# A selective scan and a routed feed-forward layer on one core: products with C on VectorE, a shorter scan in four classes, three routing rounds, gates on pairs of tiles

## The chip, the cores and the metric

The kernel runs on one core of one Trainium2 chip. All arithmetic is float32. The metric is the device time of one execution in microseconds (us). Several executions of the same kernel were timed; their median is the number to beat, and one further execution was recorded by the hardware profiler.

The engines are called as in the profile: PE is TensorE (PEld its weight loads), DVE is VectorE, ACT is ScalarE, POOL is GpSimd, SP is the engine that only issues transfers here (SPq in the rows).

## The reference, cut to what matters

x has 4 sequences of 1024 positions with 128 features.

```python
h = layernorm(x)                                   # over the 128 features
x_dbl = h @ W_x                                    # 64 columns for delta, 16 for B, 16 for C
delta = softplus(x_dbl[..., :64] @ W_dt + b_dt)    # [b, l, d]
A = -exp(A_log)                                    # [d, 16 states]
dA = delta * A                                     # [b, l, d, n]
dA_cumsum = exp(reverse cumulative sum of dA over later positions)
xs = cumsum(delta * h * B * dA_cumsum, l) / (dA_cumsum + 1e-12)
y = sum over n of xs * C  +  h * D
x = x + y @ W_out + b_out
h = layernorm(x)
shared = silu(h @ sW1 + sb1) @ sW2 + sb2
gate = the two largest of 8 experts' sqrt(softplus(h @ routing_W.T + bias)), zero elsewhere
routed = sum over e of gate_e * (silu(h @ rW1_e + rb1_e) @ rW2_e + rb2_e)
x = x + shared + routed
```

Because of the 1e-12 in the quotient, and of a cumulative decay that underflows far from a sequence's end, only the last positions of each sequence get something from the scan; the rest of y is h * D. State n decays n+1 times as fast as the first, so it needs fewer positions. The inputs give `A = -(n + 1)`.

## The kernel before

**Units.** The 32 tiles of 128 positions are worked on as 8 units v = 0 to 7 of four tiles (512 positions, `HT`). The last two units (6 and 7) hold the last 256 positions of all four sequences: the tail. Only they depend on the scan. For units 0 to 5 the attention part is one matmul group with a centred `diag(D) W_out` (`attn_out`, L896), then `residual1` on DVE (L1178), the statistics of the second norm (`stats2`), the scaling by ACT (`scale2`, L614), four transposes by PE (`turn2`, L855) and ACT's copy back (`evac2`, L594).

**Feed-forward.** For each unit: `up(v, k)`, k = 0 to 4, is a 128x512 product on PE (L939; two experts each, k = 4 the shared one), `silu(v, k)` on ACT (L623), `gate(v, k)` on DVE (L1330) multiplies the four expert tiles by the gates spread over partitions (`gwide`), `down(v)` is 20 matmuls on PE (L954; each is two records in the trace), `residual2(v)` on DVE (L1335), `store(v)` on SP.

**Routing rounds.** The gates are computed in rounds of two units: `router` on PE (L928, for both units), `choose` on DVE (13 small instructions on 128x64, L1283 to L1305), `exponents` and `roots` on ACT, between which POOL does `softplus` (six instructions, L447 to L458), `settle` on DVE (L1321), `turn_gates` on PE (L868), `gates_out` on ACT (gTs, L594). Then SP writes the gates to memory (`gate_rows`, L314, and waits for the landing) and for each unit issues `widen(v)`: eight transfers that spread the eight gate rows over partitions (L323) and one of the rows themselves (L327). There are four rounds.

**The tail's scan.** `stats_tail`, `norm_tail`, `turn_tail` and `tail_out` make the normalised tail txT; `delta` and `states` are its products; `size` and `logarithm` on ACT and `positive` and `deltas` on DVE give delta (tdl) and its reverse sums (tsu). The B and C rows go to memory (`states_to_rows`, L340) and come back spread over all partitions, one transfer per state (L351). The states lie in five classes `(first state, number of states, positions)`. With B = 4 sequences a class has `4 * number * positions` elements per partition; the five have 1024, 1024, 128, 1024 and 1024, together 4224. For each class: `decay` (ACT, into fa), `restart` (POOL, a memset), `scan_inputs` (DVE, L1231, B times tw in fv), `scan` (DVE, L1238, from fa and fv into fv), `weight` (ACT, into fs), `weigh` (DVE, L1245, fv = (fs + 1) * fv), `weight_C` (POOL, L464, fv = fv * C), `sum_class` (DVE, L1262 and L1252), at the end `own` (DVE, L1274, adds h * D). C is loaded into fa, the buffer of the decays, so `spread_C(c)` on SP waits until the class has been scanned. Then `attn_out` of units 6 and 7 (L899), and their feed-forward.

**What sets the order.** Every engine has one queue, written out by hand as a list of calls; an instruction whose semaphore isn't there stops all that stand behind it on its engine, SP's transfers too. The order in which PE's transposes share one bank is a table (`TURNS`). ACT needs one of two function tables, and every `to_logs` (L649) and `to_silu` (L652) is a load. A general path behind a flag isn't run with these inputs: `far_enough` and `raise_flag` compare the slowest decay over each class's positions with -104.

## Time and profile before

| what | value |
|---|---|
| median of 3 runs | 166.64 us (163.6 to 167.9) |
| the profiled execution | 164.0 us, its span 162.1 us |
| DVE busy | 117.0 us (72%), 305 instructions |
| PE busy | 115.1 us (71%) |
| ACT busy | 88.8 us (55%) |
| POOL busy | 70.7 us (44%) |
| chain that ended last | DVE 22%, ACT 20%, PE 17%, DMA 12%, POOL 11%, issue 9%, SP queue 6% |

How to read it: the span is what the profiler's records cover, and 1.9 us of the execution lie outside. No engine is busy all the time and the chain passes through all of them, so the totals don't say what bounds the kernel; one has to go by stages. In the timeline's rows the columns are start (us), busy (us), engine, line, operation, output and inputs with shapes, count, and in brackets the idle time before with what ended it. Merged rows cover several instructions.

### The profile page before, as it was taken

The numbers are of one execution on the slowest core, as the hardware profiler recorded it, in microseconds if no ns is written. First come the engines' busy times: TensorE is split into PE (matmuls) and PEld (weight loads), VectorE is DVE, ScalarE is ACT, GpSimd is POOL, SyncE is SP. The second block draws the span as 40 slices with busy tenths as digits, with TensorE's granted clock in tenths as the row PEclk, the third lists the DMA queues.
The fourth block names the chain that finished last, engine by engine and source line by source line (L and its number), as shares of the span: only waits on it lengthen the run. The fifth ranks groups of instructions, "written<-read, shape, count | busy, mean of one in ns | idle before, by whom it ended". The sixth has DMA issues, their size and how long they took to land.

```text
span 162.1 us, 2146 instructions
## 1 busy us (share of the span) xinstructions
PE 115.1 (71%) x589; PEld 77.4 (48%) x589; DVE 117.0 (72%) x305; ACT 88.8 (55%) x154; POOL 70.7 (44%) x103
## 2 busy tenths in 40 slices
PE   0494996885999986592890008697978998967590
PEld 0474453431477365251510005691975773938490
DVE  0689984737989995999999979999866562062710
ACT  3315999998993986975489060007061999210000
POOL 5889588050318919359709995060050320000000
PEclk9999999999999999876558555569999999999999
DMA  4996000016552683000799764000365600265721
GB/s 132 384 387 222 2 0 6 0 35 194 197 170 77 236 155 71 8 0 0 115 288 254 170 207 145 21 0 0 99 177 191 194 6 2 71 215 169 234 82 38
DMA packets 17697, 20.08 MB, mean 124 GB/s; under 512 B 2672, under 2 KB 10672, under 8 KB 17680
## 3 DMA queue, kind: packets, MB, share of 16 engines
q1 hardware_dynamic: 17168, 19.33, 40.3%
q10 hardware_dynamic: 512, 0.56, 1.2%
q8 instruction: 7, 0.11, 0.3%
q14 instruction: 10, 0.08, 0.2%
HBM read 17.40 MB, written 2.47 MB: 123 GB/s over the span
## 4 chain that ended last, share of the span: by engine, by line
DVE 22%; ACT 20%; PE 17%; DMA 12%; POOL 11%; issue 9%; SPq 6%; DVEq 0%; ACTq 0%; POOLq 0%
PE bank L939 7%; PE bank L954 6%; DVE gt L1330 5%; ACT gt L623 5%; SPq L323 5%; ACT L649 5%; DMA fa<-states_row 4%; ACT L652 3%; DMA xa<-in_x 3%; ACT xn L614 3%; DVE fv L1238 3%; DVE ysum L1262 2%; POOL lgd L450 2%; DVE st L1120 2%; POOL ra L433 2%
## 5 line engine op out<-in xcount | busy, mean ns | idle before, releaser
L939 PE MATMUL bank<-xT,centred 128*128 128x512 f32 (+1 forms) x80 | 45.6, 678 | 5.9 <-ACT gt L623 3.1
L954 PE MATMUL bank<-w,gt 128*128 128x128 f32 (+1 forms) x320 | 42.2, 293 | 6.6 <-DVE yo L1335 3.2
L954 PEld LDWEIGHTS bank<-w,gt 128*128 128x128 f32 (+1 forms) x320 | 40.6, 206 | 11.5 <-DVE yo L1335 5.2
L623 ACT ACTIVATE gt<-bank,ffn 128x512 f32<-128x512 f32 (+1 forms) x40 | 26.0, 682 | 24.0 <-PE bank L954 11.8
L1330 DVE TENSOR_TENSOR gt<-gt,gwide 128x512 f32<-128x512 f32 x32 | 25.6, 824 | 15.7 <-DMA gwide<-gates_row 15.5
L939 PEld LDWEIGHTS bank<-xT,centred 128*128 128x128 f32 (+1 forms) x80 | 12.7, 194 | 22.1 <-issue 13.1
L414 POOL TENSOR_TENSOR rs<-rs,mhalf 128x4 f32<-128x4 f32 x14 | 16.5, 1179 | 1.1
L412 POOL TENSOR_TENSOR rs<-mv,epsv 128x4 f32<-128x4 f32 x14 | 4.1, 290 | 27.2 <-DVE mv L1124 27.1
L614 ACT ACTIVATE xn<-ra,rs 128x128 f32<-128x128 f32 x32 | 10.2, 390 | 9.2 <-POOL rs L414 9.2
L464 POOL TENSOR_TENSOR fv<-fv,fa 128x1024 f32<-128x1024 f32 (+1 forms) x5 | 10.2, 2054 | 10.9 <-DVE fv L1245 5.8
L652 ACT ACT_TABLE_LOAD x10 | 12.8, 1283 | 0.2
L649 ACT ACT_TABLE_LOAD x10 | 12.8, 1283 | 0.2
L1238 DVE TENSOR_TENSOR_SCAN fv<-fa,fv 128x1024 f32<-128x1024 f32 (+1 forms) x5 | 11.2, 2257 | 0.0
L928 PEld LDWEIGHTS bank<-centred,xT 128*128 128x128 f32 x64 | 9.0, 212 | 4.3 <-ACT xT L594 2.7
L868 PE MATMUL bank<-ident,gval 128*64 128x128 f32 x4 | 1.3, 316 | 12.9 <-DVE gval L1321 12.9
L433 POOL TENSOR_TENSOR ra<-xa,first 128x512 f32<-128x512 f32 x8 | 10.3, 1288 | 0.0
L855 PE MATMUL bank<-ident,xn 128*128 128x128 f32 x32 | 5.5, 298 | 6.5 <-ACT xn L614 5.6
L928 PE MATMUL bank<-centred,xT 128*128 128x8 f32 x64 | 8.9, 266 | 0.8 <-ACT xT L594 0.8
L1178 DVE SCALAR_TENSOR_TENSOR ra<-bank,rs,ra 128x128 f32<-128x128 f32 x24 | 6.7, 342 | 3.1 <-issue 2.5
L855 PEld LDWEIGHTS bank<-ident,xn 128*128 128x128 f32 x32 | 3.9, 151 | 9.6 <-ACT xn L614 5.2
L896 PE MATMUL bank<-cwout,fs 128*128 128x128 f32 x48 | 7.3, 305 | 0.5 <-DVE cwout L1134 0.5
L896 PEld LDWEIGHTS bank<-cwout,fs 128*128 128x128 f32 x48 | 6.6, 214 | 2.1 <-issue 2.1
(110 smaller groups left out, 157.3 us busy)
## 6 DMA issues: line engine op xcount, KB each, us to landing
gwide<-gates_row SPq DMA_DIRECT2D x64, 128.0 KB, 3.0
xa<-in_x SPq DMA_DIRECT2D x8, 256.0 KB, 6.0
out<-yo SPq DMA_DIRECT2D x16, 128.0 KB, 2.2
fs<-in_xT SPq DMA_DIRECT2D x6, 256.0 KB, 6.4
fv<-states_row SPq DMA_DIRECT2D x9, 64.0 KB, 2.8
fa<-states_row SPq DMA_DIRECT2D x9, 64.0 KB, 2.8
fv<-states_row SPq DMA_DIRECT2D x1, 512.0 KB, 4.7
fv<-states_row SPq DMA_DIRECT2D x4, 128.0 KB, 4.5
```

Of the source, the lines that this page charges most:

```text
L414: pool.tensor_tensor(rs, rs, mhalf[:, 0:n], ALU.pow).then_inc(ready, 1)
L433: pool.tensor_tensor(unit(ra, u), unit(xa, u), bout[:, :].unsqueeze(1).to_broadcast([P, TH, P]), ALU.add).then_inc(res_init, 1)
L614: op = act.activation(xn2[:, v % 2, t, :], unit(ra, v)[:, t, :], ACT.Copy, scale=rs2[:, v % 2, t:t + 1])
L623: act.activation(gt[0:n, v % SLOTS, k, :], bank[0:n, 2 + j % 3, :], ACT.Silu, bias=b1[0:n, k:k + 1]).then_inc(f_silu, 1)
L649: act.preload_act_table_set("natural_log_exp_and_others")
L652: act.preload_act_table_set("silu_and_others")
L896: mm = pe.matmul(dst, xT1[:, u, P * t:P * t + P], cwout[:, :], start=True, stop=True)
L928: mm = pe.matmul(bank[:, 7, at + E * t:at + E * t + E], xT2[:, v % FEATS, P * t:P * t + P], rwT, start=True, stop=True)
L939: pe.matmul(bank[0:m, 2 + j % 3, :], w1[:, P * k:P * k + m], xT2[:, v % FEATS, :], start=True, stop=True).then_inc(f_up, 1)
L954: mm = pe.matmul(bank[:, down_bank(v, t), P * t:P * t + P], gt[0:n, v % SLOTS, k, P * t:P * t + P], w2[0:n, k, :], start=(k == order[0]), ...
L1238: dve.tensor_tensor_scan(flat(fv, c), flat(fa, c), flat(fv, c), 0.0, ALU.mult, ALU.add)\
L1330: dve.tensor_tensor(g, g, gwide[:, v % 2, k, :], ALU.mult).then_inc(f_g, 1)
```

## The change

1. **C in a buffer of its own.** A new buffer `fc` takes C. `spread_C` no longer waits for the scans, only for `t_dl`. `weigh` becomes fs = (fs + 1) * fc, which doesn't need the scan; the new `product` on DVE is fv = fv * fs, one instruction per class; `weight_C` on POOL is gone.
2. **Fewer positions, four classes**: 192, 2x112, 4x56 and 9x32 positions; 768, 896, 896 and 1152 elements per partition, together 3712.
3. **Sums.** yT is a buffer of its own. ACT fills it with h * D (`skip`), `own` is gone, and `sum_class` adds the states of a class by halving instead of by a reduction. `positive` moves from DVE to ACT (a Relu in `size`).
4. **Three routing rounds**, of units 0 to 2, 3 to 5, and 6 and 7.
5. **Gates on pairs**: `gate` multiplies two tiles (128x1024) at once, 16 instructions instead of 32; it waits for four transfers of `widen` instead of two.
6. **The order of every queue is written anew**, with 9 `to_logs` and 9 `to_silu` instead of 10 and 10.

```diff
-CLASSES = [(0, 1, 256), (1, 2, 128), (15, 1, 32), (3, 4, 64), (7, 8, 32)]
-SCANS = (0, 3, 1, 2, 4)
+CLASSES = [(0, 1, 192), (1, 2, 112), (3, 4, 56), (7, 9, 32)]
+SCANS = (0, 2, 1, 3)
...
-ROUND = 2 * TH
+ROUNDS = ((0, 1, 2), (3, 4, 5), (6, 7), (8, 9, 10), (11, 12, 13), (14, 15))
+ROUND = TH * max(len(r) for r in ROUNDS)
...
+        yT = sb("yT", [P, B, TAIL])
+        fc = sb("fc", [P, total])
...
-        TURNS = [("second", 0), ("second", 1), ("second", 2), ("gates", 0), ("tail", 0), ("tail", 1),
+        TURNS = [("second", 0), ("second", 1), ("second", 2), ("tail", 0), ("tail", 1), ("gates", 0),
...
             def widen(v):
-                past(sp, f_g, NB * (v - 1))
+                past(sp, f_g, 2 * (v - 1))
                 for e in range(E):
...
-                      .then_inc(f_wide[v % 2][e // EB], 16)
+                      .then_inc(f_wide[v % 2][e // (2 * EB)], 16)
...
             def spread_C(c):
-                sp.wait_ge(t_h, SCANS.index(c) + 1)
-                over_partitions(fa, c, N, C_in[c])
+                sp.wait_ge(t_dl, 2)
+                over_partitions(fc, c, N, C_in[c])
...
-            def weight_C(c):
-
-                pool.wait_ge(t_zc, SCANS.index(c) + 1)
-                pool.wait_ge(C_in[c], 16 * CLASSES[c][1])
-                pool.tensor_tensor(flat(fv, c), flat(fv, c), flat(fa, c), ALU.mult).then_inc(t_yc, 1)
...
+                act.activation(half_of(tre, k).rearrange("p b w -> p (b w)"), bank[:, out_bank("delta", k), :], ACT.Relu,
+                               bias=bdt[:, :]).then_inc(t_re, 1)
...
+            def skip(k):
+                act.wait_ge(turn_read, turn_no("tail", k))
...
+                act.activation(yT[:, :, :].rearrange("p b w -> p (b w)")[:, n * k:n * (k + 1)],
+                               txT[:, TH * k:TH * (k + 1), :].rearrange("p t q -> p (t q)"), ACT.Copy,
+                               scale=dcol[:, :]).then_inc(t_skip, 1)
...
             def weigh(c):
 
-                dve.wait_ge(t_h, SCANS.index(c) + 1)
-                dve.wait_ge(t_s, c + 1)
-                dve.scalar_tensor_tensor(out=flat(fv, c), in0=flat(fs, c), scalar=1.0, in1=flat(fv, c),
-                                         op0=ALU.add, op1=ALU.mult).then_inc(t_zc, 1)
+                dve.wait_ge(t_s, c + 1)
+                dve.wait_ge(C_in[c], 16 * CLASSES[c][1])
+                dve.scalar_tensor_tensor(out=flat(fs, c), in0=flat(fs, c), scalar=1.0, in1=flat(fc, c),
+                                         op0=ALU.add, op1=ALU.mult).then_inc(t_zc, 1)
+
+            def product(c):
+
+                dve.wait_ge(t_h, SCANS.index(c) + 1)
+                dve.wait_ge(t_zc, c + 1)
+                dve.tensor_tensor(flat(fv, c), flat(fv, c), flat(fs, c), ALU.mult).then_inc(t_yc, 1)
...
             def sum_class(c):
 
+                dve.wait_ge(t_skip, 2)
                 dve.wait_ge(t_yc, SCANS.index(c) + 1)
...
+                n = ns
+                while n > 1:
+                    h = n // 2
+                    add(v[:, 0:h], v[:, 0:h], v[:, n - h:n])
+                    n -= h
+                last = yT[:, :, TAIL - w:TAIL]
+                dve.tensor_tensor(last, last, v[:, 0], ALU.add).then_inc(t_own, 1)
...
-            def gate(v, *ks):
-                for k in ks:
-                    dve.wait_ge(f_wide[v % 2][k], 16 * EB * (v // 2 + 1))
-                    dve.wait_ge(f_silu, NK * v + k + 1)
-                    g = gt[:, v % SLOTS, k, :]
-                    dve.tensor_tensor(g, g, gwide[:, v % 2, k, :], ALU.mult).then_inc(f_g, 1)
+            def gate(v, *halves):
+                for h in halves:
+                    ks = slice(2 * h, 2 * h + 2)
+                    dve.wait_ge(f_wide[v % 2][h], 16 * 2 * EB * (v // 2 + 1))
+                    dve.wait_ge(f_silu, NK * v + 2 * h + 2)
+                    g = gt[:, v % SLOTS, ks, :]
+                    dve.tensor_tensor(g, g, gwide[:, v % 2, ks, :], ALU.mult).then_inc(f_g, 1)
```

In the rows of order below, each line is an instruction (or a run of equal ones) with its line number in the kernel that it belongs to. The first place is SP's queue from the first round's gates on, up to the transfers of B (fv) and C. Before:

```order
L314 DMA gates_row<-gTs 64x128
L323 DMA gwide<-gates_row 64x512 x8
L327 DMA gt<-gates_row 8x512
L323 DMA gwide<-gates_row 64x512 x8
L327 DMA gt<-gates_row 8x512
L340 DMA states_row<-rows 32x1024
L340 DMA states_row<-rows 32x4x128
L340 DMA states_row<-rows 32x4x64
L340 DMA states_row<-rows 32x4x32
L351 DMA fv<-states_row 128x128 x8
L351 DMA fv<-states_row 128x1024
```

And now, from the last of the B and C rows written to memory on (L337 is the row transfer of `widen`, L361 the spreading of B into fv and of C into fc):

```order
L350 DMA states_row<-rows 32x4x32
L333 DMA gwide<-gates_row 64x512 x8
L337 DMA gt<-gates_row 8x512
L361 DMA fc<-states_row 128x768
L361 DMA fv<-states_row 128x448 x2
L361 DMA fv<-states_row 128x768
L361 DMA fc<-states_row 128x128 x9
L361 DMA fc<-states_row 128x448 x2
L361 DMA fv<-states_row 128x128 x9
L361 DMA fv<-states_row 128x224 x4
```

The rows of B and C are written ahead of unit 1's gates instead of behind them, and 12 of the 16 transfers of C stand among the 16 of B, where before all of C came after the scans.

The second place is the end of the scan on DVE. Before (the last two rows are the sum of h * D and unit 2's residual):

```order
L1245 SCALAR_TENSOR_TENSOR fv<-fs,fv 128x1024
L1330 TENSOR_TENSOR gt<-gt,gwide 128x512 x2
L1252 TENSOR_TENSOR fv<-fv 128x4x32
L1252 TENSOR_TENSOR fv<-fv 128x4x128 x2
L1262 TENSOR_REDUCE ysum<-fv 128x4x32
L1252 TENSOR_TENSOR fv<-fv,ysum 128x4x32
L1274 SCALAR_TENSOR_TENSOR fv<-txT,first,fv 128x1024
L1335 TENSOR_TENSOR yo<-ra,bank 128x512
```

And now (L1236 is `weigh`, L1243 `product`, L1229 the scan, L1249 and L1265 the sums, L1329 unit 2's residual, L1324 the pair gates of unit 3):

```order
L1236 SCALAR_TENSOR_TENSOR fs<-fs,fc 128x1152
L1243 TENSOR_TENSOR fv<-fv,fs 128x896
L1249 TENSOR_TENSOR fv<-fv 128x448
L1265 TENSOR_TENSOR yT<-yT,fv 128x4x112
L1229 SCALAR_TENSOR_TENSOR fv<-fa,fv 128x1152
L1243 TENSOR_TENSOR fv<-fv,fs 128x1152
L1249 TENSOR_TENSOR fv<-fv 128x512
L1249 TENSOR_TENSOR fv<-fv 128x256
L1249 TENSOR_TENSOR fv<-fv 128x128 x2
L1265 TENSOR_TENSOR yT<-yT,fv 128x4x32
L1329 TENSOR_TENSOR yo<-ra,bank 128x512
L1324 TENSOR_TENSOR gt<-gt,gwide 128x1024 x2
```

The last class's scan now follows most of the other classes' work and is followed at once by its product and its sums; no gates stand between them.

## Rows read from the trace of the kernel before

**Rows 1.** Windows: us; busy (x) of PE PEld DVE ACT POOL; PEclk, DMA, GB/s

```profile
76.40:99.50 23.10, 10.66 (x25) 4.97 (x24) 21.47 (x26) 12.69 (x19) 17.21 (x11) 0.57 0.78 195
99.50:113.80 14.30, 10.74 (x44) 8.00 (x43) 14.06 (x17) 3.21 (x5) 3.19 (x2) 0.68 0.09 24
127.40:162.10 34.70, 25.96 (x175) 20.37 (x174) 13.31 (x30) 11.80 (x19) 2.21 (x6) 1.00 0.34 108
```

**Rows 2.** Timeline of DVE, scan stage

```profile
70.44 1.19 DVE L1231 TENSOR_TENSOR fv<-fv,tw 128x1024 f32<-128x1024 f32 x1
71.56 2.28 DVE L1238 TENSOR_TENSOR_SCAN fv<-fa,fv 128x1024 f32<-128x1024 f32 x1
...
78.31 4.00 DVE L1238 TENSOR_TENSOR_SCAN fv<-fa,fv 128x1024 f32<-128x1024 f32 x1
...
85.55 4.42 DVE L1245 SCALAR_TENSOR_TENSOR fv<-fs,fv 128x1024 f32<-128x1024 f32 x2
...
96.71 2.85 DVE L1330 TENSOR_TENSOR gt<-gt,gwide 128x512 f32<-128x512 f32 x1
...
103.92 1.22 DVE L1245 SCALAR_TENSOR_TENSOR fv<-fs,fv 128x1024 f32<-128x1024 f32 x1
105.06 3.44 DVE L1330 TENSOR_TENSOR gt<-gt,gwide 128x512 f32<-128x512 f32 x2
...
112.48 1.28 DVE L1274 SCALAR_TENSOR_TENSOR fv<-txT,first,fv 128x1024 f32<-128x1024 f32 x1
```

**Rows 3.** Timeline of POOL, scan stage

```profile
77.26 2.90 POOL L439 TENSOR_TENSOR fs<-tsu,aval 128x1024 f32<-128x1024 f32 x1
85.32 2.39 POOL L464 TENSOR_TENSOR fv<-fv,fa 128x1024 f32<-128x1024 f32 x1 [5.16 <-DMA fa<-states_row]
...
94.36 4.65 POOL L464 TENSOR_TENSOR fv<-fv,fa 128x1024 f32<-128x1024 f32 x2
...
105.22 2.73 POOL L464 TENSOR_TENSOR fv<-fv,fa 128x1024 f32<-128x1024 f32 x1 [4.93 <-DVE fv L1245]
```

**Rows 4.** Timeline of ACT: the first silu, the gates of round 0

```profile
17.21 0.69 ACT L623 ACTIVATE gt<-bank,ffn 128x512 f32<-128x512 f32 x1
...
32.48 0.25 ACT L594 COPY gTs<-bank 64x128 f32<-64x128 f32 x1
```

**Rows 5.** Timeline of SP's queue

```profile
34.58 4.93 SPq L323 DMA_DIRECT2D gwide<-gates_row  x8
39.56 0.53 SPq L327 DMA_DIRECT2D gt<-gates_row  x1
...
45.62 1.74 SPq L340 DMA_DIRECT2D states_row<-rows  x4
48.76 7.46 SPq L351 DMA_DIRECT2D fv<-states_row  x16
```

**Rows 6.** Groups of instructions by line and form: busy, mean ns, idle before

```profile
L1262 DVE TENSOR_REDUCE ysum<-fv 128x256 f32<-128x1024 f32 x1 | 1.9, 1939 | 0.0
...
L652 ACT ACT_TABLE_LOAD x10 | 12.8, 1283 | 0.2
```

**Rows 7.** Transfers by issue: KB each, median us to landing

```profile
fv<-states_row SPq DMA_DIRECT2D x4, 128.0 KB, 4.5
fv<-states_row SPq DMA_DIRECT2D x2, 256.0 KB, 7.4
```

**Rows 8.** Timeline of PE and DVE after the scan

```profile
102.86 6.54 PE L954 MATMUL bank<-w,gt 128*128 128x128 f32 x32 [2.12 <-DVE gt L1330]
...
115.71 4.63 PE L954 MATMUL bank<-w,gt 128*128 128x128 f32 x40
...
127.40 0.22 DVE L1283 TENSOR_TENSOR lg<-bank,ffn 128x64 f32<-128x64 f32 x1 [1.46 <-PE bank L928]
...
130.51 0.36 DVE L1283 TENSOR_TENSOR oh<-oh 128x64 f32<-128x64 f32 x1
...
158.06 0.42 DVE L1343 TENSOR_TENSOR yo<-ra,bank 128x256 f32<-128x256 f32 x1 [1.74 <-PE bank L954]
```

More of the change, by code:

```diff
@@ new lines, in choose @@
+                most(top, logits, r_pick, done + 1)
+                small(ALU.is_equal, one, logits, over_experts(top), r_pick, done + 2)
+                small(ALU.mult, two_of, one, ramps, r_pick, done + 3)
+                most(place, two_of, r_pick, done + 4)
+                small(ALU.is_equal, one, ramps, over_experts(place), r_pick, done + 5)
+                dve.scalar_tensor_tensor(out=others, in0=one, scalar=TAKEN,
+                                         in1=logits, op0=ALU.mult, op1=ALU.add).then_inc(r_pick, 1)
@@ L1379, in _ @@
+            scan(0)
+            scan_inputs(1)
+            weigh(1)
+            product(0)
+            stats2(5)
+            scan_inputs(2)
+            raise_flag()
+            residual2(1)
+            scan_inputs(3)
+            scan(2)
+            scan(1)
+            gate(2, 0, 1)
             choose(1)
[L1380 to L1383 removed]
+            weigh(2)
+            product(2)
+            sum_class(0)
             settle(1)
[L1385 removed]
@@ L1386, in _ @@
[L1386 to L1405 removed]
+            sum_class(2)
```

555 lines of the change are left out of this document (245 added, 310 removed).

## The prediction

> **What bounds the kernel now.** I read the windows by stage first. From 76 to 114 us DVE is busy 21.47 of 23.10 us and 14.06 of 14.30 us, while PE has 10.66 and 10.74 us of work and is granted 0.57 and 0.68 of its clock [rows 1]. So in the middle the work of PE and ACT waits for DVE. The timeline then shows what DVE's busy time is made of [rows 2]: a scan of 1024 elements is 2.28 us at 71.56 but 4.00 us at 78.31; two `weigh` take 4.42 us at 85.55, where one takes 1.22 at 103.92; a single gate takes 2.85 us at 96.71. POOL's rows for the same moments explain each one [rows 3]: its product of 77.26 ends at 80.16, and 80.16 + 2.2 is the scan's end, 82.31; its product of 85.32 ends at 87.71, and two `weigh` of 1.15 from there end at 90.0; its two products from 94.36 end at 99.01, and the gate ends at 99.56; its product of 105.22 ends at 107.95, beside two gates that take 3.44. These busy times are waiting on POOL: 4.00 - 2.28 = 1.7, 4.42 - 2.3 = 2.1, 2.85 - 0.65 = 2.2 and 3.44 - 1.3 = 2.1, in all 8.1 us. The views of the queues add why C is late: the buffer of C is that of the decays, so the first product on POOL waited 5.16 us for its transfer [rows 3]. The scan's last step ends at 112.48 + 1.28 = 113.76 [rows 2]; the logits of units 6 and 7 are there at 127.40, and from there to the end of the span it is 34.7 us [rows 1, 8]. This last part is a chain: routing, one landing, then the transfers of two units, then `down`.
>
> I place the new queues along these durations, with five stations: the first round's gates, the last transfer of B, the end of the scan, the logits of unit 7, the end.
>
> **Station 1, the first gates: +7.3 us.** Before, the first silu starts at 17.21 and the first gates are copied at 32.48 [rows 4]. Now `scale2(1)` stands on ACT ahead of `evac2(0)`, and waits for unit 1's norm; POOL has it at about 16.0 (its list puts `with_bias(2)` ahead of it), so unit 0's features are out at 17.9, the table at 19.2 (1.28 for a load [rows 6]), the first silu at 19.5. The round needs three units. Six more silus at 0.65, two copies, one scaling follow, to 27.5; PE ends the three routers at 28.6; 13 small instructions are 130.87 - 127.40 = 3.5 us at 64 elements [rows 8], about 3.7 at 96. `roots(0)` stands behind `size(0)`: table at 35.3, three activations 2.0, two roots 0.5, so the gates are settled at 38.1; `scale2(3)`, 1.3, stands ahead of the copy: 40.0. At nothing I cost `positive` (now 0.65 on ACT, inside that 2.0) and one of the two table loads saved, 1.28 each, since ACT waits later anyway.
>
> **Station 2, the last of B: 73.2.** From the copy it is 1.85 us to the first of `widen`'s issues (32.73 to 34.58), and 5.45 for its eight issues with the gap and the row transfer [rows 4, 5]: 42.0 and 47.4. The rows of B and C: 1.74 and 1.4 to their landing (47.36 to 48.76 [rows 5]), 50.6. `widen(1)`: 56.0. Then 12 transfers of C and 16 of B stand in a row, at 7.46 / 16 = 0.466 us each [rows 5]: 13.05, so 69.05. Before, B was all issued at 56.2. What waits behind them is `widen(2)`, and on DVE the gates of unit 2; they are due at 80 and it lands at 77. The landing of a transfer of this size is between 4.5 and 7.4 us from issue [rows 7]; near the lower end, as these are of 112 KB, the last of B is there at about 73.2. So DVE, which now has everything up to the first scan and the first product done at 69.5 and a norm to 70.7, idles some 2.5 us. A bound on this term: 8.0 for every landing instead of 4.1 would make it 77.
>
> The Trainium skill, page "DMA: Bandwidth & Descriptors", section "Latency and other measured facts", speaks against this part: an access to HBM costs 0.2 us on average and 2 us at high load, and is most of a transfer's fixed cost. Putting 3.3 MB of C and B into 13 us is such a load, and by the page these landings would be up to 1.8 us longer than lone ones. The medians between 4.5 and 7.4 us were measured under a load of half that, so the trace leaves it open.
>
> **Station 3, the scan's end: 101.0 instead of 113.8.** DVE's queue from `scan_inputs(2)` on, in elements times the rows' rates (1.19 us per 1024 for a product, 1.14 for `weigh`, 2.2 for a scan [rows 2], 0.62 for a gate tile or an add of 512, 0.3 to 0.35 for adds of 128 to 224). `scan_inputs(2)`, flag, residual of unit 1, `scan_inputs(3)`: 1.05 + 0.4 + 0.6 + 1.33. Two scans of 896: 3.86. Pair gates of unit 2: 2.4. `choose(1)`: 3.7. `weigh(2)`, `product(2)`: 2.1. `sum_class(0)` 0.9, `settle(1)` 0.3, `sum_class(2)` 1.4. `weigh(3)` 1.33, `product(1)` 1.04, `sum_class(1)` 1.35. Scan of 1152 2.5, its product 1.35, its sums 2.1. Together 27.7, hence 100.9. By parts against before: the products cost DVE 3712 x 1.16 ns = 4.3, shorter classes save 512 elements in three passes, 2.3; `own` is gone, 1.28; halving replaces two reductions of 1.94 each [rows 6] and five adds, 7.5 with `own` to 5.8; the fourth round's `choose` is gone, 3.5, partly before this stretch; the waiting on POOL is gone, 8.1, as POOL has after about 64 only memsets, norms and two `softplus`; C is no longer awaited. Two more things must not be late. `roots(1)` is at 89.7 (ACT waits from 79 to 83 for `choose(1)`, and PE with it), and `settle(1)` stands in DVE's queue at 89.4: equal. If POOL's `softplus(1)` is slowed again it is late by 1 us.
>
> **Pair gates: nothing.** A pair is 1.2 us, two tiles 1.24 to 1.3; what it costs is the wait for four transfers instead of two, 1.2 us at the first pair of a unit, seen only where DVE waits for them, in the last two units; there the second pair decides, and that is no later.
>
> **Station 4, the logits of unit 7: 116.6 instead of 127.4.** The residual of unit 6 came 1.25 us after the scan's end; now unit 2's residual and the pair gates of unit 3 stand ahead, 0.7 + 2.4. So its statistics start at 105.1 instead of 115.74, and the chain from them is the same one of 11.5 us.
>
> **Station 5, the end: 34.7 us behind, as before.** The rounds' chain is the same. `turn_gates(2)` stands behind `down(4)` and two `up`, and the copy behind five silus: 9 to 9.5 us from the logits, where it was 9.8. SP then has no store between the two `widen` (0.9 us earlier), but `residual2(6)` now stands behind the last gates, and `down_last` needs its bank: about 1 later. These cancel. 116.6 + 34.7 = 151.3.
>
> **PE's clock: +2.0.** Before, PE was at 0.57 and 0.68 until 113.8 [rows 1], and a `down` at that level takes 6.54 x 40 / 32 = 8.2 us instead of 4.6 [rows 8]. PE pauses in the new order too, at 80 to 86 and 99 to 101. Unit 3's `down` at 104 is now on the path to the transposes of unit 6; at the low level it costs 3.6 more. Bounds are 0 and 3.6 for one `down`, 7 if unit 4's is slow as well; I take 2.0. The span is then 153.3, and the execution 155.2 with the 1.9 outside.
>
> This is against 164.0 of the profiled execution: -8.8. The runs spread from 163.6 to 167.9 with a median of 166.64, so the same step from the median would be 157.8, and a median that is close to the profiled execution 155.2. I say 155.5, its own range 151.5 to 160.
>
> **Rivals.** *Greater gain.* The first round's delay is an estimate of many short steps, and the clock may cost nothing: 2.0 and 2.5 us less, 151. For it: PE is busy from 91 on. Against it: every hand placement leaves out small waits.
>
> *The clock stays low to the end of the round.* Both `down` and some seven `up` at twice the time, between 104 and 124: 3.6 + 3.6 less what lies beside the routing, +5, so 160.5. For it: 0.57 for 23 us with PE half busy [rows 1]. Against it: unit 2's `down` and steady work precede it.
>
> *The transfers come late.* All landings 4 us later, and as `widen(2)` stands behind them unit 2's gates too: 155.2 + 4 + 3 for the round behind = 162.
>
> *The burst and the clock together* leave the change within 2% of none: 155.2 + 7 + 3 = 165.
>
> *Slower.* The 8.1 us are work and not waiting: that is, DVE is slow in this stretch by its own access, whatever POOL does. Then the products' 4.3 us come on top, the delay of the first gates is carried through (7.3), and what is saved is 2.3 + 1.7 + 3.5. The scan's end is at 113.8 + 4.3 + 7.3 - 7.5 = 117.9 and the execution takes 164.0 + 4.1 + 2 of the post-scan order = 170. It decides when a scan of about 900 elements takes over 3 us with POOL idle. Against it: each of the four long instructions ends where POOL's end and its own short duration put it. The Trainium skill, page "SBUF — State Buffer", section "SBUF: two separate sides", says that the port pair of the two engines is an exclusive lock held for a whole instruction, so that a DVE instruction with two SBUF inputs blocks fully; by that rule the lost time goes with POOL's products, and this rival would have no chance at all. I leave it one for the carried delay.
>
> **How the numbers follow.** Forecast 155.5: 0.50. Greater gain 151: 0.14. Clock 160.5: 0.15. Late transfers 162: 0.10. Both 165: 0.06. Slower 170: 0.05. 2% of 166.64 is 3.3 us, so faster means below 163.3, and slower above 170.0. About what a measurement can tell is that 2%, given the runs' spread. Faster: 0.50 + 0.14 + 0.15 + most of 0.10 = 0.86; same 0.10; slower 0.04. The range that holds 8 in 10 goes from 149.5 to 163.
>
> **What would show it right or wrong.** Right: gTs is first copied near 40; the last B transfer is issued near 69; no DVE instruction of the scan takes twice the time of its size while POOL is idle; the last add of yT ends near 101; the logits of unit 7 are read near 116.6; from there 35 us remain. Wrong: the copy well before or behind 40; DVE idle over 5 us ahead of the last `scan_inputs`; a low granted clock beyond 110; DVE waiting for `roots(1)`; or the last stretch longer than 37 us, with `down_last` waiting for `residual2(6)`.

## The result and the profile after

| what | before | after |
|---|---|---|
| median of the runs | 166.49 us (163.6 to 168.4, 10 runs) | 154.2 us (151.5 to 155.3, 10 runs) |
| ratio | 1 | 0.9245, 95% interval 0.914 to 0.935 |
| the profiled execution | 164.0 us, span 162.1 | 150.25 us, span 148.4 |
| DVE busy | 117.0 us | 101.7 us, 275 instructions |
| PE, ACT, POOL busy | 115.1, 88.8, 70.7 us | 110.0, 85.5, 51.9 us |

Faster by 7.5% in the median; 155.5 was forecast. The executions of after fall into a shorter kind (150.25 to 152.0, four of twelve) and a longer one (152.7 to 155.3, eight), so where two kernels are less than 5 us apart their shorter executions are compared as well. All twelve lie under the fastest execution of before, 163.6. The profiled execution of after is of the shorter kind and lies 4 us under the median. Its mean granted clock is 0.943, and most of the runs without a profile had 0.89 to 0.92. What that means is below, under PE's clock.

The windows of the two stages of [rows 1], and of the tail from the logits of unit 7 on (columns as there):

```profile
76.40:99.50 23.10, 12.80 (x51) 8.34 (x50) 21.96 (x35) 9.53 (x15) 2.60 (x6) 0.70 0.34 96
99.50:113.80 14.30, 12.50 (x86) 9.94 (x86) 9.71 (x25) 6.23 (x14) 4.20 (x4) 1.00 0.52 161
114.10:148.40 34.30, 26.55 (x177) 20.51 (x176) 12.94 (x25) 9.45 (x18) 2.10 (x6) 1.00 0.32 97
```

From 76 to 99.5 DVE is as full as before (21.96 of 23.10 us). From 99.5 on it is busy 9.71 us of 14.30, and PE has 12.50 us of work there, all of it at the high clock level. The stations, in DVE's timeline (after's lines: L1222 `scan_inputs`, L1229 scan, L1324 pair gates, L1265 the sums into yT, L1116 statistics, L1270 logits):

```profile
55.62 3.25 DVE L1324 TENSOR_TENSOR gt<-gt,gwide 128x1024 f32<-128x1024 f32 x2
...
61.17 2.89 DVE L1222 TENSOR_TENSOR fv<-fv,tw 128x768 f32<-128x768 f32 x1
64.10 1.76 DVE L1229 TENSOR_TENSOR_SCAN fv<-fa,fv 128x768 f32<-128x768 f32 x1
...
71.64 1.09 DVE L1222 TENSOR_TENSOR fv<-fv,tw 128x896 f32<-128x896 f32 x1 [1.74 <-DMA fv<-states_row]
...
74.89 3.92 DVE L1229 TENSOR_TENSOR_SCAN fv<-fa,fv 128x896 f32<-128x896 f32 x2
78.74 2.32 DVE L1324 TENSOR_TENSOR gt<-gt,gwide 128x1024 f32<-128x1024 f32 x2
...
99.45 0.29 DVE L1265 TENSOR_TENSOR yT<-yT,fv 128x128 f32<-128x128 f32 x1
...
103.36 0.87 DVE L1116 BATCH_NORM_STATS2 st<-ra 128x6 f32<-128x128 f32 x4
...
114.10 0.23 DVE L1270 TENSOR_TENSOR lg<-bank,ffn 128x64 f32<-128x64 f32 x1 [4.72 <-issue]
```

And the first gates on ACT, the transfers of C and B on SP's queue, and the last `down` on PE:

```profile
37.83 0.24 ACT L588 COPY gTs<-bank 96x128 f32<-96x128 f32 x1
```

```profile
53.63 0.35 SPq L361 DMA_DIRECT2D fc<-states_row  x1
54.02 1.38 SPq L361 DMA_DIRECT2D fv<-states_row  x3
55.44 5.79 SPq L361 DMA_DIRECT2D fc<-states_row  x11
61.27 7.33 SPq L361 DMA_DIRECT2D fv<-states_row  x13
```

The reader sees two scans of 896 at 1.96 us each, where a scan of 1024 beside POOL was 4.00 [rows 2]; the last sum done at 99.74 instead of 113.76; and, ahead of the first scan, places where POOL still holds DVE: two pair gates at 55.62 take 3.25 us, where they take 2.32 at 78.74, and `scan_inputs(0)` at 61.17 takes 2.89, where it takes 0.95 in the trace of the kernel with spread_C(3) late. POOL's other products are still in the change, `many_weights` (L439 in the kernel before) among them, and stand ahead of the scans now.

### The profile page after: what moved, and what is told of

Its sections match the earlier page's. It is cut to its first block, busy times and chain, and to the rows that moved or that the text cites. A ratio compares the mean times of both kernels' runs of the same rounds, so it can differ in the third digit from the quotient of the medians.

```text
span 148.4 us, 2066 instructions
## 1 busy us (share of the span) xinstructions
PE 110.0 (74%) x588; PEld 74.3 (50%) x588; DVE 101.7 (68%) x275; ACT 85.5 (58%) x148; POOL 51.9 (35%) x91
## 4 chain that ended last, share of the span: by engine, by line
SPq 23%; PE 17%; DVE 16%; ACT 14%; issue 11%; DMA 10%; POOL 5%; POOLq 0%; DVEq 0%; ACTq 0%
SPq L333 12%; SPq L361 9%; PE bank L939 6%; PE bank L954 6%; DVE fv L1229 3%; ACT gt L618 3%; ACT L647 3%; DMA gwide<-gates_row 2%; DVE fv L1249 2%; DMA fv<-states_row 2%; DMA gates_row<-gTs 2%; DMA first<-in_w_first 2%; POOL rs L420 2%; ACT L644 2%; PE bank L928 2%
## 5 line engine op out<-in xcount | busy, mean ns | idle before, releaser
L939 PE MATMUL bank<-xT,centred 128*128 128x512 f32 (+1 forms) x80 | 43.9, 657 | 12.9 <-ACT gt L618 12.9
L954 PEld LDWEIGHTS bank<-w,gt 128*128 128x128 f32 (+1 forms) x320 | 38.9, 200 | 10.7 <-issue 4.2
L954 PE MATMUL bank<-w,gt 128*128 128x128 f32 (+1 forms) x320 | 40.4, 285 | 5.2 <-DVE yo L1329 2.7
L1324 DVE TENSOR_TENSOR gt<-gt,gwide 128x1024 f32<-128x1024 f32 x16 | 20.0, 1273 | 14.7 <-DMA gwide<-gates_row 14.7
L420 POOL TENSOR_TENSOR rs<-rs,mhalf 128x4 f32<-128x4 f32 x14 | 15.2, 1082 | 1.1
L644 ACT ACT_TABLE_LOAD x9 | 11.5, 1283 | 0.2
L647 ACT ACT_TABLE_LOAD x9 | 11.5, 1283 | 0.2
L439 POOL TENSOR_TENSOR ra<-xa,first 128x512 f32<-128x512 f32 x8 | 9.0, 1130 | 0.0
L1229 DVE TENSOR_TENSOR_SCAN fv<-fa,fv 128x896 f32<-128x896 f32 (+2 forms) x4 | 8.2, 2076 | 0.1
L1329 DVE TENSOR_TENSOR yo<-ra,bank 128x512 f32<-128x512 f32 x7 | 4.8, 681 | 4.4 <-PE bank L954 4.4
L1222 DVE TENSOR_TENSOR fv<-fv,tw 128x896 f32<-128x896 f32 (+2 forms) x4 | 6.4, 1598 | 1.7 <-DMA fv<-states_row 1.7
L1116 DVE BATCH_NORM_STATS2 st<-ra 128x6 f32<-128x128 f32 x32 | 6.9, 278 | 0.1
```

The lines of the kernel that those rows point to most:

```text
L420: pool.tensor_tensor(rs, rs, mhalf[:, 0:n], ALU.pow).then_inc(ready, 1)
L644: act.preload_act_table_set("natural_log_exp_and_others")
L647: act.preload_act_table_set("silu_and_others")
L939: pe.matmul(bank[0:m, 2 + j % 3, :], w1[:, P * k:P * k + m], xT2[:, v % FEATS, :], start=True, stop=True).then_inc(f_up, 1)
L954: mm = pe.matmul(bank[:, down_bank(v, t), P * t:P * t + P], gt[0:n, v % SLOTS, k, P * t:P * t + P], w2[0:n, k, :], start=(k == order[0]), ...
L1229: dve.tensor_tensor_scan(flat(fv, c), flat(fa, c), flat(fv, c), 0.0, ALU.mult, ALU.add)\
```

## Experiments: the change built up in the old order

Four kernels start from the kernel before and keep its order, four rounds, `own` and single gates. Because fc needs room in SBUF and takes over the buffer of `positive`'s result, the classes are shortened in all four (256, 2x112, 32, 4x56 and 8x32 positions, 3968 elements). No run here has fc together with the full 4224 elements, so that the change's second part is needed for the first is not shown by a run.

**The positions alone.**

```diff
-CLASSES = [(0, 1, 256), (1, 2, 128), (15, 1, 32), (3, 4, 64), (7, 8, 32)]
+CLASSES = [(0, 1, 256), (1, 2, 112), (15, 1, 32), (3, 4, 56), (7, 8, 32)]
+        fx = sb("fx", [P, B * TAIL])
-        tre = per_seq(cut(fs, UA * HT, B * TAIL))
+        tre = per_seq(cut(fx, 0, B * TAIL))
```

> The kernel before with shorter classes alone (256, 2x112, 4x56 and the two of 32 positions; 3968 elements instead of 4224; the delta buffer that shared the end of fs gets its own place). Theory A, that DVE's time in the scan stage is in good part waiting for POOL's products: three DVE passes and one POOL pass over 256 elements fewer, some 1.2 us on DVE, so 1 to 2 us less than before. Theory B, that the shorter scan is the main part of the gain: 4 us or more.

165.35 us, ratio 0.9785 (0.973 to 0.985). The medians are 1.1 us apart, as theory A has it; the three shorter executions (162.3 to 163.6) lie some 3.5 us under before. So the runs don't decide between the two theories. The trace does better: from the first scan to the last sum it is 39.6 us, where it was 42.2 before.

**C's buffer as well**, the products still on POOL.

```diff
             def spread_C(c):
-                sp.wait_ge(t_h, SCANS.index(c) + 1)
-                over_partitions(fa, c, N, C_in[c])
+                sp.wait_ge(t_dl, 2)
+                over_partitions(fc, c, N, C_in[c])
```

> As a0, and C in a buffer of its own, loaded in the old order behind B (all of C but the last class ahead of unit 2's gates), still multiplied on POOL. Theory A: the 5.2 us wait of POOL for C goes, but POOL's products still stop DVE's scans; 2 to 4 us less than a0. Theory C, that late C was the whole loss: 6 us or more less than a0.

163.49 us, 0.9755 (0.967 to 0.984): no difference from the kernel without the buffer can be told, and neither theory's amount came. POOL's wait for C is gone in the trace, but from the first scan to the last sum it is 39.3 us instead of 39.6. Freeing C from the decays' buffer is worth next to nothing while POOL's products stay.

**The products on DVE as well.**

```diff
-                pool.tensor_tensor(flat(fv, c), flat(fv, c), flat(fc, c), ALU.mult).then_inc(t_yc, 1)
...
-                dve.scalar_tensor_tensor(out=flat(fv, c), in0=flat(fs, c), scalar=1.0, in1=flat(fv, c),
+                dve.scalar_tensor_tensor(out=flat(fs, c), in0=flat(fs, c), scalar=1.0, in1=flat(fc, c),
...
+                dve.tensor_tensor(flat(fv, c), flat(fv, c), flat(fs, c), ALU.mult).then_inc(t_yc, 1)
```

> As a1, with the products on DVE instead of POOL (weigh makes (fs+1)*C, then one product per class), all in the old order. Theory A: DVE gets 4 us more work but no instruction of it takes twice its time any more; 3 us or more less than a1. Theory C, DVE bound by its work: 2 to 4 us more than a1.

162.53 us, 0.9723 (0.967 to 0.977). This is the core of the forecast, and beside its neighbour it gives 1 us in the median, which is not clear of the runs' spread; the expected 3 us or more did not come. The groups of DVE's instructions up to the last sum show why. Before, the gates, the scans, `weigh`, `settle` and one instruction of `choose`:

```profile
L1330 DVE TENSOR_TENSOR gt<-gt,gwide 128x512 f32<-128x512 f32 x16 | 14.6, 957 | 0.0
L1238 DVE TENSOR_TENSOR_SCAN fv<-fa,fv 128x1024 f32<-128x1024 f32 (+1 forms) x5 | 11.2, 2257 | 0.0
L1245 DVE SCALAR_TENSOR_TENSOR fv<-fs,fv 128x1024 f32<-128x1024 f32 (+1 forms) x5 | 7.4, 1493 | 0.0
...
L1321 DVE TENSOR_TENSOR gval<-oh,gact 128x64 f32<-128x64 f32 x3 | 2.7, 901 | 6.4 <-ACT gact L646 6.4
...
L1283 DVE TENSOR_TENSOR oh<-lg,m 128x64 f32<-128x64 f32 x3 | 2.1, 699 | 0.1
```

and with the products on DVE:

```profile
L1323 DVE TENSOR_TENSOR gt<-gt,gwide 128x512 f32<-128x512 f32 x16 | 10.1, 680 | 0.0
L1228 DVE TENSOR_TENSOR_SCAN fv<-fa,fv 128x1024 f32<-128x1024 f32 (+2 forms) x5 | 8.9, 1800 | 0.0
...
L1239 DVE TENSOR_TENSOR fv<-fv,fs 128x1024 f32<-128x1024 f32 (+2 forms) x5 | 6.5, 1292 | 0.5
L1235 DVE SCALAR_TENSOR_TENSOR fs<-fs,fc 128x1024 f32<-128x1024 f32 (+2 forms) x5 | 5.3, 1057 | 0.0
...
L1276 DVE TENSOR_TENSOR oh<-lg,m 128x64 f32<-128x64 f32 x3 | 2.1, 701 | 0.1
...
L1314 DVE TENSOR_TENSOR gval<-oh,gact 128x64 f32<-128x64 f32 x3 | 1.2, 385 | 5.7 <-ACT gact L636 5.7
```

The same 16 gates cost 4.5 us less, the scans 2.3, `weigh` 2.1 and `settle` 1.5 (a part of the scans' and `weigh`'s is the 6% fewer elements, about 1.1 us). So some 8 to 9 us of waiting on POOL did go, as forecast, and 6.5 us of products came in its place (1.5 of them a wait on POOL again, below). `choose` did not change: what holds it are POOL's other products (`tw`, `with_bias`, `many_weights`), which stay. `many_weights` also explains one row of the 8.1. The scan of 4.00 in [rows 2] stood beside it and not beside a product with C, and with the products on DVE it holds the first of them instead:

```profile
81.25 2.76 DVE L1239 TENSOR_TENSOR fv<-fv,fs 128x1024 f32<-128x1024 f32 x1
```

What the steps are worth can't be read from the moment of the last sum alone. In two of these traces the first gates are copied about 3 us late, since PE ran partly at the low clock level between 10 and 20 us (0.83 granted, where the other three show 1.00). So it is read from the first scan on:

| kernel | first gates copied | first scan starts | last sum ends | from scan to sum |
|---|---|---|---|---|
| before | 32.48 | 71.56 | 113.76 | 42.2 |
| positions alone | 34.98 | 73.67 | 113.31 | 39.6 |
| C's buffer | 32.69 | 71.83 | 111.10 | 39.3 |
| products on DVE | 35.43 | 74.57 | 111.71 | 37.1 |
| gates behind (next) | 32.18 | 70.87 | 105.53 | 34.7 |

The products alone give 2.1 us in this stretch, the three steps together 5.1, and not 8.

**Unit 3's gates behind the last sum.**

```diff
-            gate(3, 0, 1)
             weigh(4)
-            gate(3, 2, 3)
...
             own()
             residual2(2)
+            gate(3, 0, 1, 2, 3)
...
-            store(2)
             widen(4)
             widen(5)
+            store(2)
```

> The kernel before with C's buffer, the shorter classes and the products on DVE (the run at 162.5), and of the new order one thing alone: unit 3's four gates stand behind own and unit 2's residual, and SP's store(2) behind widen(4) and widen(5). Before, own ended at 111.7, residual1(6) then waited 1.6 us for PE and unit 4's and 5's gates for 3 us of transfers. If the new order's gain comes from work taken out from ahead of the last sum, it ends at 109.1, and the run takes 1.5 to 2.5 us less, 160.5. Rival: the order behind the last sum gives it all back (gates stand ahead of unit 6's statistics instead), then 162.5 again.

163.77 us in the median (160.4 to 164.5, 4 runs), before 166.16. The expected 160.5 came in one run of four (160.43), and against the shorter executions of the kernel without this edit (161.7 to 162.5) it is 1.3 us or more shorter, about as expected; one run is thin evidence. In the trace `own` does end early, at 105.5 instead of 111.7. Of this 2.5 us are the moved gates; the other 3.7 lie ahead of the first scan, where the earlier trace had lost time to the low clock, and are no gain of the edit. The statistics of unit 6 start at 109.17 instead of 114.60. Yet the span is 161.8, against 162.0, as this trace loses its time later: from the statistics to the logits of unit 7 it is 16.8 us, where it was 11.7 in both the kernel before and the one with the products on DVE. The place is in PE's timeline. After a pause of 2.35 us PE works at the low level, 1.2 GHz, on the very stretch that everything waits for:

```profile
116.29 2.07 PE L929 MATMUL bank<-xT,centred 128*128 128x512 f32 x2 [2.35 <-ACT xT L584]
118.16 1.71 PE L918 MATMUL bank<-centred,xT 128*128 128x8 f32 x8
119.72 2.05 PE L929 MATMUL bank<-xT,centred 128*128 128x512 f32 x2
```

Two `up` matmuls take 2.05 us here; in the kernel before the same take 1.10, after a pause of 1.41. From 115 to 130 the granted clock is 0.54. No run here takes the pause away, so that the pause brings the low level is read from this and not shown. Neither the theory nor its rival had named this. It is the forecast's rival of the low clock, in another kernel than the one it was written for.

The DVE busy time up to the last sum adds the steps up (windows from 0 to that moment, in order: before, products on DVE, gates behind, the change; DVE is the third pair):

```profile
0.00:113.76 113.76, 76.97 (x328) 46.77 (x328) 95.22 (x251) 72.23 (x124) 66.01 (x93) 0.85 0.43 124
```

```profile
0.00:111.71 111.71, 77.38 (x328) 46.64 (x328) 90.18 (x256) 71.81 (x124) 54.05 (x88) 0.88 0.43 124
```

```profile
0.00:105.53 105.53, 74.48 (x328) 44.49 (x328) 87.69 (x252) 71.85 (x124) 53.38 (x88) 0.89 0.50 141
```

```profile
0.00:99.74 99.74, 70.67 (x325) 43.56 (x325) 79.24 (x226) 69.54 (x117) 45.61 (x81) 0.91 0.45 140
```

The busy time of DVE falls by 5.0, 2.5 and 8.5 us, the idle time is 18.5, 21.5, 17.8 and 20.5 us, the second of them with the 3 us lost to the clock at the start. The last 8.5 are the rest of the change, read from the groups: the instructions of `choose` take 7.1 us instead of 12.3, `positive` is gone (1.5), the sums take 5.6 instead of 7.1, and the last 256 elements less and the cheaper products some 3, with some 3 us or more given back (instructions early on that now meet POOL, such as those of `far_enough`, 2.1 us for 0.8). So `choose` is the largest part of this last step. Of its 5.2 us only 1.6 are the round fewer (two rounds of 96 elements ahead of the last sum instead of three of 64); 3.6 are three instructions of the second round, which POOL's products with two SBUF inputs (`tw`, `with_bias`, `many_weights`) held at 50 to 56 us in the old order. No experiment takes the three rounds, the sums, `positive` or the new order apart from each other: these parts are read from DVE's busy time alone.

## Experiments: parts taken out of the change, or put on top

**The products back on POOL**, in the new order, fc kept.

```diff
             def product(c):
-                dve.wait_ge(t_h, SCANS.index(c) + 1)
...
-                dve.tensor_tensor(flat(fv, c), flat(fv, c), flat(fs, c), ALU.mult).then_inc(t_yc, 1)
+                pool.wait_ge(t_h, SCANS.index(c) + 1)
...
+                pool.tensor_tensor(flat(fv, c), flat(fv, c), flat(fs, c), ALU.mult).then_inc(t_yc, 1)
```

> The kernel after with its four products on POOL instead of DVE, softplus of round 1 behind the first. Theory A: DVE's scans and weighs beside a product wait for it, and the sums wait for POOL's slower products (2.4 us per 1024 instead of 1.2); the last sum ends 4 us or more later than at 99.7 and the execution takes 4 us or more longer than after. Theory C: DVE has 4.3 us less to do, the last sum ends 2 us earlier or at the same time.

159.22 us, 0.9465 (0.940 to 0.953): 5 us slower than the change in the median, some 6 between the shorter executions (157.3 and 158.2 against 150.25 to 152.0). Between the last scan and its sums DVE now waits for POOL, and two adds of 448, 1.05 us in the change, take 2.85:

```profile
91.99 2.85 DVE L1253 TENSOR_TENSOR fv<-fv 128x448 f32<-128x448 f32 x2
...
97.89 2.56 DVE L1239 TENSOR_TENSOR_SCAN fv<-fa,fv 128x1152 f32<-128x1152 f32 x1
103.24 1.80 DVE L1253 TENSOR_TENSOR fv<-fv 128x512 f32<-128x512 f32 x4 [2.79 <-POOL fv L470]
```

From the first scan to the last sum it is 38.7 us instead of 35.6; another 2.4 stand already at the first gates' copy, which is the clock (below), and 2.3 come behind the last sum (16.7 us to the logits instead of 14.4; the granted clock there is 0.85). The products on DVE are worth 2.1 us from the first scan to the last sum in the old order and 3.1 in the new one, where DVE has little else to do while it waits for a class's product.

**Does POOL hold DVE?** Two products on POOL that nothing uses, first placed behind `restart(3)`:

```diff
+            for i in range(2):
+                pool.tensor_tensor(tab[...], mask[...], mask[...], ALU.mult).then_inc(idle_c, 1)
+                pool.wait_ge(idle_c, i + 1)
             softplus(1)
```

> The kernel after with two extra products of 128x1024 on POOL, from and to buffers that nobody uses then, in POOL's idle time behind the last restart (from 71.4 us). If a POOL product stops DVE's instructions with two SBUF inputs (theory A), DVE's instructions there wait 2 to 2.4 us for each, and the last sum comes 3 to 4.8 us later. If the two only share bandwidth or not at all: under 1 us.

155.62 us, 0.9395 (0.932 to 0.947). The run is longer by what the theory said, but the trace doesn't bear the theory out, so it is inconclusive: the products ran while DVE waited for a transfer and read from PSUM, and held only one `scan_inputs` (2.07 us instead of 1.34); the last sum was 3.8 us late, 3.0 of them already at `scan_inputs(2)`, which waited for its transfer of B (unit 0's `down` had run partly at the low level, 5.69 us for 34 matmuls instead of 4.06). So they were placed again, behind a wait for `scan_inputs(3)` in the kernel with spread_C(3) late (further down):

```diff
+            pool.wait_ge(t_v, 4)
             for i in range(2):
```

> The kernel of the run with spread_C(3) late, and two idle products of 128x1024 on POOL (tab = mask * mask, used by nothing) that start when scan_inputs(3) is done, so beside the two scans of 896 elements and unit 2's pair gates, which took 3.92 and 2.32 us alone (6.2 together). A POOL product of 1024 takes 2.3 us alone. Theory (an instruction of DVE with two inputs from SBUF and one of POOL exclude each other): DVE's four instructions and POOL's two take turns and end after 6.2 + 2 x 2.3 = 10.8 us at most, at least 9; one scan shows 3.5 to 4.3 us; the last sum comes 3 to 4.5 us later than 98.8. Rival (they share, and DVE is slow by its own access): the scans stay near 1.95 each, the four take 6.2 to 7 us, and the last sum does not move.

DVE and POOL in that run:

```profile
75.55 5.58 DVE L1235 TENSOR_TENSOR_SCAN fv<-fa,fv 128x896 f32<-128x896 f32 x2
81.05 3.98 DVE L1330 TENSOR_TENSOR gt<-gt,gwide 128x1024 f32<-128x1024 f32 x2
```

```profile
75.70 7.11 POOL L559 TENSOR_TENSOR tab<-mask 128x1024 f32<-128x1024 f32 x2 [0.99 <-DVE fv L1228]
```

5.58 - 3.92 and 3.98 - 2.32 are both 1.66 us. Each product of POOL costs DVE 1.66, and POOL pays too: 7.11 for what it did in 4.59 in the run above. (3.92 and 2.32 are these instructions beside an idle POOL.) The four DVE instructions take 9.5 us, as expected, and nothing of the rival is left. From the first scan to the last sum it is 37.1 us instead of 33.8, twice 1.66 more. The median is 156.98, where the kernel without the two products had 149.74 on another chip; the one execution of the shorter kind, 151.91, is 1.7 us or more above that kernel's (148.9 to 150.2). The rest of the gap between the medians goes, by this trace, with the clock (below): it is low at the start and at the last `down`.

**Single gates again**, in the new order.

```diff
-                    ks = slice(2 * h, 2 * h + 2)
-                    dve.wait_ge(f_wide[v % 2][h], 16 * 2 * EB * (v // 2 + 1))
+                for k in [2 * h + i for h in halves for i in range(2)]:
+                    dve.wait_ge(f_wide[v % 2][k], 16 * EB * (v // 2 + 1))
```

> The kernel after with the gates on single tiles as before: 32 instructions of 128x512, each waiting for two transfers. As forecast, pairs are worth nothing: within 1 us of after. The rival, that half the instructions saves DVE time in the scan stage: 1.5 us or more longer than after.

152.94 us, 0.9211 (0.912 to 0.931): no difference from the change can be told. The median is 1.3 us lower, the shortest execution (152.0) 1.8 higher, so the runs alone don't rule out the rival's 1.5 us. The trace does: four single gates take 2.46 to 2.49 us, two pairs 2.32 to 2.35. Beside POOL the pairs have an edge: four singles took 4.89 us where two pairs take 3.25.

**Fewer positions still.**

```diff
-CLASSES = [(0, 1, 192), (1, 2, 112), (3, 4, 56), (7, 9, 32)]
+CLASSES = [(0, 1, 176), (1, 2, 96), (3, 4, 48), (7, 9, 28)]
```

> The kernel after with still fewer positions: 176, 2x96, 4x48, 9x28, so 3248 elements instead of 3712. If the stretch from the last B to the last sum is DVE's work alone, the last sum comes 464 x (1.16 + 1.14 + 1.16 + 2.2) ns = 2.6 us earlier, less what lies ahead of the last B; the execution 2 to 2.6 us shorter. If another queue bounds it (roots of round 1, PE): under 1 us.

152.64 us, 0.9209 (0.909 to 0.933). The profiled execution takes 148.52, 1.7 us under that of the change; 2 to 2.6 were expected. The last sum ends at 98.4, 1.3 earlier: DVE, done sooner, waits 3.02 us for the last of B instead of 1.74.

**spread_C(3) behind spread_C(2)**, so that B's transfers come first.

```diff
-            spread_C(3)
             spread_C(1)
...
             store(1)
+            spread_C(3)
             gate_rows(1)
```

> The kernel after with the nine transfers of C of the last class issued behind unit 2's gates and the third class's C, not among those of B; they are needed only at 90 us. The last of B is issued 4.2 us earlier, so DVE's wait of 1.74 us at 69.9 goes and unit 2's gates land earlier: the last sum 1.7 us earlier, the execution 1 to 2 us shorter. If something else holds that stretch: no change.

149.74 us, 0.9021 (0.892 to 0.912). The median is 4.5 us under that of the change, but three of the four executions are of the shorter kind; among these it is 148.9 to 150.2 against 150.25 to 152.0, so 1 to 2 us, as expected. The wait for B is gone and the last sum ends at 98.75, 1.0 us earlier.

**Unit 6's residual between the last two pair gates**, in the change as it was: unlike what the expectation says, spread_C(3) is not late in this kernel, and its neighbour is the change.

```diff
-            gate(7, 0, 1)
+            gate(7, 0)
             residual2(6)
+            gate(7, 1)
```

> The changed kernel with spread_C(3) behind store(1), and with unit 6's residual between the two pair gates of unit 7 instead of behind both. In the changed kernel down(6) of the last unit waited 2.27 us at the end, for that residual's bank. If this wait is on the last chain, the residual comes 1.2 us earlier and the second pair gate 0.7 later, so that the end comes 0.5 to 1.0 us earlier than with the first edit alone (149.7, ratio 0.902): 149.0, ratio 0.897. The rival: the last pair gate decides and not the bank, then it is 0.7 us later or the same.

151.55 us in the median (149.0 to 152.7, 6 runs), 0.8996 (0.893 to 0.906). Its two executions of the shorter kind (149.0 and 149.3) lie 1 us or more under those of the change. From the logits of unit 7 to the start of the last addition of the output it is 29.14 us, where it was 30.24 in the change (29.95 with spread_C(3) late): 1.1 us, a little over the expected.

**The residual first, with the fewer positions.** Here too spread_C(3) stands where the change has it, as SP's queue shows: the eleven transfers of C are still ahead of the last thirteen of B.

```profile
55.92 6.17 SPq L361 DMA_DIRECT2D fc<-states_row  x11
62.14 6.88 SPq L361 DMA_DIRECT2D fv<-states_row  x13
```

```diff
-CLASSES = [(0, 1, 192), (1, 2, 112), (3, 4, 56), (7, 9, 32)]
+CLASSES = [(0, 1, 176), (1, 2, 96), (3, 4, 48), (7, 9, 28)]
...
-            gate(7, 0, 1)
+            gate(7, 0)
             residual2(6)
+            gate(7, 1)
```

> The kernel of the run with unit 6's residual first, with 176, 2x96, 4x48 and 9x28 positions as well: 3248 elements instead of 3712 in four DVE passes of about 1.15 us per 1024 and one of 2.2. That is 464 elements in weigh, product, inputs and sums (4 x 0.52) and the scan (1.0): 3.1 us less DVE work, of which the earlier run of these positions alone showed 1.6 us. There a transfer of B was awaited 3.0 us; with spread_C(3) late B is there earlier, so here nearly all should count: 2.5 us less than the other run, 146.5, ratio 0.883. The rival: DVE waits for ACT's decays, weights or for the transfers instead, then under 1 us.

147.84 us (147.3 to 149.0, 6 runs), 0.8924 (0.888 to 0.897). This is the best kernel of the study. All six executions are of the shorter kind; against those of the change (150.25 to 152.0) it is about 3 us, and against those of the kernel with the residual alone 1.3. The expected 2.5 rested on B coming earlier, which this kernel doesn't have: DVE still waits 1.13 us for B, and the last sum ends at 98.02. The late spread_C(3) together with the fewer positions was not run.

## PE's clock: the 4 us between the profile and the median

The traces of the new order fall into two kinds, and they part in PE's first work, by the first `up` of unit 0 at the latest. In the change's trace and in that of the kernel with the residual first:

```profile
13.41 2.02 PE L895 MATMUL bank<-cwout,fs 128*128 128x128 f32 x16 [2.45 <-DVE centred L1136]
...
18.25 3.60 PE L939 MATMUL bank<-xT,centred 128*128 128x512 f32 x8
```

```profile
13.36 3.75 PE L895 MATMUL bank<-cwout,fs 128*128 128x128 f32 x16 [2.31 <-DVE centred L1136]
...
19.61 5.27 PE L939 MATMUL bank<-xT,centred 128*128 128x512 f32 x8
```

The 16 matmuls behind a pause of about the same length, 2.45 and 2.31 us, run at the high level (2.4 GHz) in one execution and at the low one (1.2 GHz) in the other, and so do the eight `up` behind them. In the second trace all that follows is 3.0 us late: the gates are copied at 40.83 instead of 37.83, and the last sum ends at 102.97 instead of 99.74. Five of the new order's nine traces copy them at 37.8 to 38.2, three at 39.9 to 40.2, one at 40.8. The old order has the same two kinds, as its table above shows. A second place is the last `down`. In three traces it is 6.29 to 6.36 us after a wait for unit 6's residual of 2.28 to 2.59 us, in four others 4.73 after 1.99 to 2.27. From the kernel with POOL's two products in the scans, and from the change:

```profile
144.92 6.36 PE L960 MATMUL bank<-w,gt 128*128 128x128 f32 x40 [2.34 <-DVE yo L1335]
```

```profile
139.57 4.73 PE L954 MATMUL bank<-w,gt 128*128 128x128 f32 x40 [2.27 <-DVE yo L1329]
```

With the residual first this wait is 0.78 us or less and no trace has the slow last `down`. The two places together are 3.7 to 4.6 us, the size of the gap between 150.25 and 154.2. That the runs without a profile lose it in just these two places is not shown. Their lower mean clock (0.89 to 0.92) is a weak sign of it: the kernel with the residual first and the fewer positions had its shortest execution at 0.900 and longer ones at 0.93. The Trainium skill, page "TensorE: Matmul & The Clock Gate", Part 1, says that the throttled state is the default and that activity releases it; by that rule pauses are the place to look. These traces agree as far as the low stretches shown here have a pause in front of them, and they add that pauses of nearly the same length are followed by either level.

## Why the prediction was right, step by step

**Station 1, gates copied: 38.1, not 40.0.** The first silu came as forecast (19.32, for 19.5). ACT's steps behind it overlap by a tenth each and the table stood at 34.0 instead of 35.3. In four of nine traces it is at 40 to 41, by the clock, which this station had no term for.

**Station 2, the last of B: 71.6, not 73.2.** Issuing the 28 transfers began at 53.63, 2.4 us ahead of the forecast, and took to 68.60, 15.0 us instead of 13.05: 0.46 us each for the first three of B, but 0.53 and 0.56 each for the 24 behind them, not the 0.466 of [rows 5]. The last landing took 3.0 us from there, under the 4.5 of [rows 7]. So the better start and landing and the slower issue partly cancelled. The prediction was wrong to call the load before half of this one: there the 16 transfers brought 2.2 MB in 7.46 us, a rate no lower than 3.3 MB in 15.0. The Trainium skill, page "DMA: Bandwidth & Descriptors", section "Latency and other measured facts", would have an access to HBM take up to 2 us under load. This landing, at the end of the burst, shows no such addition: the transfers of `widen` land in 3.0 us in the median too. But the nine transfers of 64 KB of C in the middle of the burst took 4.2 us in the median, where nine of that size took 2.8 in the kernel before. DVE's wait was 1.74 (about 2.5 forecast).

**Station 3, the last sum: 99.74, not 101.0.** From the last of B on it took 28.1 us, 27.7 forecast: the sum held, and so did the mechanism of its largest term, which the two idle products show as 1.66 us each. Its size was right (8.1 forecast for the scan stage, some 8 measured up to the last sum, in the old order), though 1.7 of it were `many_weights` and not a product with C, and the products cost 4.5 us (4.3 forecast). The term that was too small in the comparison with before is `choose`: 3.5 forecast for a round fewer, 5.4 measured, as in the kernel before the second round's was held by POOL (its `oh<-lg,m` took 699 ns in the mean of the rounds, as shown above, and takes 258 now). That saving lies ahead of the scan. `positive`, costed at nothing, is 1.5 us of DVE, also ahead of it.

**Pair gates: nothing.** Borne out by the trace (0.14 us a unit beside an idle POOL); the runs (152.94 against 154.2, intervals on top of each other) allow a microsecond or two either way.

**Station 4, logits: 114.10, not 116.6.** 14.4 us behind the last sum instead of 15.6: unit 6's attention residual starts at 102.65 without a wait, and the chain from its statistics is 10.7 instead of 11.5.

**Station 5, the tail: 34.3, forecast 34.7.** The wait of `down_last` for unit 6's residual is there (2.27 us), and setting the residual ahead of the last gate gives 1 us back.

**The clock: 0 where I put it.** The term of +2.0 was for unit 3's `down`, which ran at the high level (4.63 us for 40). The forecast of 155.5 came out near the median 154.2 because this wrong term, and the 1.3 to 2.5 us by which every station was placed too late (2.5 at the last of them), stood for something else: most likely the low clock at the start and at the last `down`. Against its own yardstick, the profiled execution, the forecast is 5 us too high (155.2 against 150.25; 2.0 are the clock, 2.5 the logits' station, 0.4 the tail), and the gain from 164.0 was 13.8 us where 8.8 was forecast. That execution came out as the rival "Greater gain" had it: 151, with the clock costing nothing and the placements too cautious. So the mechanism was right, and the total was right partly by luck.

**The slower rival** is refuted: no scan is slow with POOL idle (3.92 for two of 896, 1.76 for 768, 2.56 for 1152), and DVE's time moves with POOL's in both directions, with the products back on POOL and with the idle ones. The rivals of late transfers and of both together did not come.

## What to carry to other kernels

Where POOL and DVE work on SBUF at the same time, moving POOL's work to DVE can cost most of what it saves: here some 8 us of waiting gone, 6.5 of products come, and 2.1 us gained between the first scan and the last sum. The rest of the gain lay in what else left the stretch ahead of the last dependent instruction, here a unit's gates, a routing round and DVE's instructions beside POOL's other products; so sum DVE's busy time up to that instruction, by groups, before and after. Then compare more than one trace: a chain through PE has a second length, set by whether PE comes out of a pause at 1.2 or 2.4 GHz, and the gain of an edit can vanish in it or be feigned by it. Of `own`'s 6.2 us only 2.5 were the edit's, and the span showed 0.2.

## What the hardware showed that was not expected

- Two POOL products of 128x1024 (2.3 us each in their record) delayed two scans by 1.66 us together and two pair gates by 1.66, all with two SBUF inputs, and were themselves delayed, from 4.59 to 7.11 us for the two.
- The same PE work after nearly the same pause runs at either level from one execution to the next (3.60 or 5.27 us for eight matmuls of 512 columns).
- SP needs 0.53 to 0.56 us for each of the last 24 spreading transfers in a row of 28, against 0.466 in a row of 16 before, though most are smaller.
